# Folding the spectrum of an FFT feed-forward block in another order, in halves and partly on GpSimd, in an eight-core Trainium2 kernel

## The diff under test

The blocks are taken in the order 1, 0, 2, 3 (block 0 has a special first row that is copied in from `wrow`). Each block is loaded and summed in halves, each half with a semaphore of its own. The differences of blocks 1, 2 and 3 move from VectorE to GpSimd, those of block 0 stay. The single-column copies on GpSimd go; VectorE writes one column anew instead (128 x 1). On ScalarE, the table of `y` = 0 comes ahead of the row copies, and the table of `y` = 1 is taken in two pieces between spectrum blocks. The sums of squares for the norm are no longer taken from `gf` right behind each `gX`, but from the rounded plane `gX` later: those of `y` = 0 around block 2, those of `y` = 1 behind the first stage; and the first of the query-weight squares moves behind the first stage too. The load of the query weights waits also for the squares of `gX[0]`.

```diff
@@ -26,6 +26,7 @@
 WS = 256.0
 TINY = 1e-36
 NSLOT = 10
+BLOCKS = (1, 0, 2, 3)
 
 
 NORMS = [(1, 0), (1, 1), (1, 2), (1, 3), (2, 0), (2, 1), (1, 4), (1, 5)]
@@ -241,6 +241,12 @@
         def bank(i):
             return ps_all[:, 512 * i:512 * (i + 1)]
 
+        def fold_half(t, n, h):
+            return wst[t][:, 2048 * n + 1024 * h:2048 * n + 1024 * (h + 1)]
+
+        def sum_count(t, n):
+            return 2 * BLOCKS.index(t) + n + 1
+
         def wqsrc(j):
 
             return (wqB if j < 4 else wqA)[:, 1024 * (j % 4):1024 * (j % 4 + 1)]
@@ -304,23 +310,21 @@
             for n in range(2):
                 sy.dma_start(wst[t][:, 2048 * n:2048 * (n + 1)],
                              d_wf[128 * t:128 * (t + 1), 2048 * n:2048 * (n + 1)]
-                             ).then_inc(m_dw[t], 16)
+                             ).then_inc(m_dw[t, n], 16)
 
         @block.sync
         def _(sy):
-            sy.dma_start(wst[0][:, 0:2048], d_wf[0:128, 0:2048]).then_inc(m_dw[0], 16)
-            sy.dma_start(wst[0][:, 2048:4096], d_wf[0:128, 2048:4096]).then_inc(m_dim, 16)
-            sy_table(sy, 0)
-            for t in range(1, 4):
+            for t in BLOCKS:
                 sy_spectrum(sy, t)
-                if t == 1:
-                    sy_table(sy, 1)
+                if t < 2:
+                    sy_table(sy, 1 - t)
             sy.dma_start(smask[:, :], d_mask.ap()).then_inc(m_dsm, 16)
             sy.wait_ge(m_tu, 2)
             sy.wait_ge(m_tv, 2)
             for g in range(2):
                 sy_load(sy, g)
             sy.wait_ge(m_u, 8)
+            sy.wait_ge(m_gq, 4)
             sy_wq(sy, 0, wqA, 0)
             for g in range(2, 4):
                 sy_load(sy, g)
@@ -454,18 +458,11 @@
             gp.memset(s_ones[:, :], 1.0).then_inc(m_ones, 1)
             gp.memset(sexp[:, 0:1], -0.5).then_inc(m_exp, 1)
             gp.memset(sexp[:, 1:2], 0.5).then_inc(m_exp, 1)
-            for t in range(4):
-                w = wst[t]
-                gp.wait_ge(m_fs, t + 2)
-                gp.tensor_scalar(fold[:, 1024:1025], fold[:, 512:513], 1.0, None,
-                                 op0=ALU.mult).then_inc(m_pt, 1)
-                gp.tensor_scalar(fold[:, 1536:1537], fold[:, 0:1], 1.0, None,
-                                 op0=ALU.mult).then_inc(m_pt, 1)
-                gp.wait_ge(m_fd, t + 2)
-                gp.tensor_scalar(w[:, 0:1], w[:, 2048:2049], 1.0, None,
-                                 op0=ALU.mult).then_inc(m_pt, 1)
-                gp.tensor_scalar(w[:, 512:513], w[:, 2560:2561], 1.0, None,
-                                 op0=ALU.mult).then_inc(m_pt, 1)
+            for t in (1, 2, 3):
+                for n in range(2):
+                    gp.wait_ge(m_fs, sum_count(t, n))
+                    gp.tensor_tensor(fold_half(t, n, 0), fold_half(t, n, 0), fold_half(t, n, 1),
+                                     op=ALU.subtract).then_inc(m_fg, 1)
             gp.wait_ge(m_gy, 8)
             gp.wait_ge(m_dbias, 16)
             gp.tensor_scalar(sbias[:, :], sbias[:, :], 0.5, None,
@@ -683,10 +680,10 @@
             for y in range(2):
                 pe.wait_ge(m_tu, y + 1)
                 pe.wait_ge(m_tv, y + 1)
-                for m in range(2):
+                for pos in range(2):
                     for n in range(2):
-                        step = 2 * m + n
-                        r0 = 2 * n + m
+                        step = 2 * pos + n
+                        r0 = 2 * n + BLOCKS[2 * y + pos] % 2
                         pe.wait_ge(m_gx, 4 * y + step + 1)
                         pe.wait_ge(m_gy, 4 * y + step + 1)
                         for b in range(8):
@@ -905,31 +902,37 @@
                               ps_S[rows, :].rearrange("p (f c) -> p f c", c=64),
                               AF.Copy, scale=ROOT / SPH).then_inc(m_su, 1)
 
-        def sc_table(se, y):
+        def sc_table(se, y, v):
             se.wait_ge(m_dtab[y], 16)
             t3 = tst[:, 4096 * y:4096 * (y + 1)].rearrange("p (t v a) -> p t v a", v=2, a=512)
-            for v, (dst, by, sem_t) in enumerate(((tU, 1.0 / (32.0 * SPL), m_tu),
-                                                  (tV, 1.0 / 4096.0, m_tv))):
-                se.activation(dst[:, 2048 * y:2048 * (y + 1)].rearrange("p (t a) -> p t a", a=512),
-                              t3[:, :, v, :], AF.Copy, scale=by).then_inc(sem_t, 1)
+            dst, by, sem_t = ((tU, 1.0 / (32.0 * SPL), m_tu), (tV, 1.0 / 4096.0, m_tv))[v]
+            se.activation(dst[:, 2048 * y:2048 * (y + 1)].rearrange("p (t a) -> p t a", a=512),
+                          t3[:, :, v, :], AF.Copy, scale=by).then_inc(sem_t, 1)
+
+        def sc_row(se, n):
+            se.wait_ge(m_fs, sum_count(0, n))
+            se.copy(wst[0][0:1, 2048 * n:2048 * (n + 1)],
+                    wrow[0:1, 2048 * n:2048 * (n + 1)]).then_inc(m_row, 1)
 
         def sc_spectrum(se, t, n):
-            i = 2 * t + n
-            se.wait_ge((m_gc, m_gs)[n], 2 * (t + 1))
+            se.wait_ge((m_gc, m_gs)[n], 3 * BLOCKS.index(t) + 3)
             r0 = 2 * n + t % 2
             se.activation(gX[t // 2][:, 1024 * r0:1024 * (r0 + 1)],
                           gf[:, 1024 * n:1024 * (n + 1)], AF.Copy,
                           scale=SPL - 1.0).then_inc(m_gx, 1)
+
+        def sc_spectrum_square(se, x, r0):
+            i = 4 * x + r0
             if i:
                 se.wait_ge(m_gq, i)
-            se.activation(vc[:, :], gf[:, 1024 * n:1024 * (n + 1)], AF.Square,
-                          accum_out=gq[:, i:i + 1]).then_inc(m_gq, 1)
+            se.activation(vc[:, :], gX[x][:, 1024 * r0:1024 * (r0 + 1)].bitcast(F32), AF.Square,
+                          scale=1.0 / (SPL - 1.0), accum_out=gq[:, i:i + 1]).then_inc(m_gq, 1)
 
         def sc_first(se, i):
             x, b = i // 8, i % 8
             se.wait_ge(m_u, i + 1)
             if i == 8:
-                se.wait_ge(m_gs, 8)
+                se.wait_ge(m_gs, 12)
             se.activation(uX[x][:, 512 * b:512 * (b + 1)], bank(b), AF.Copy,
                           scale=SPL - 1.0).then_inc(m_ux, 1)
 
@@ -979,28 +982,31 @@
             se.wait_ge(m_act, 1)
             se.dma_start(wrow[0:1, :], d_wf[512:513, :]).then_inc(m_drow, 16)
             se.wait_ge(m_drow, 16)
-            for n in range(2):
-                se.wait_ge(m_fs, n + 1)
-                se.copy(wst[0][0:1, 2048 * n:2048 * (n + 1)],
-                        wrow[0:1, 2048 * n:2048 * (n + 1)]).then_inc(m_row, 1)
+            sc_spectrum(se, 1, 0)
+            sc_table(se, 0, 0)
+            sc_table(se, 0, 1)
+            sc_spectrum(se, 1, 1)
+            sc_row(se, 0)
+            sc_row(se, 1)
             sc_spectrum(se, 0, 0)
-            sc_table(se, 0)
+            sc_table(se, 1, 0)
             sc_spectrum(se, 0, 1)
-            sc_spectrum(se, 1, 0)
-            sc_spectrum(se, 1, 1)
-            sc_table(se, 1)
+            sc_table(se, 1, 1)
+            for i in range(8):
+                sc_first(se, i)
             sc_spectrum(se, 2, 0)
-            for i in range(4):
-                sc_first(se, i)
+            for r0 in range(2):
+                sc_spectrum_square(se, 0, r0)
             sc_spectrum(se, 2, 1)
-            for i in range(4, 8):
-                sc_first(se, i)
+            for r0 in range(2, 4):
+                sc_spectrum_square(se, 0, r0)
             sc_spectrum(se, 3, 0)
-            sc_square(se, 0, 0)
             sc_spectrum(se, 3, 1)
             for i in range(8, 16):
                 sc_first(se, i)
-            for j in range(1, 4):
+            for r0 in range(4):
+                sc_spectrum_square(se, 1, r0)
+            for j in range(4):
                 sc_square(se, 0, j)
             sc_norm(se, 1, 0)
             sc_planes(se, 1, 0)
@@ -1182,52 +1188,49 @@
                                         ps_S[rows, :].rearrange("p (f c) -> p f c", c=64),
                                         op0=ALU.mult, op1=ALU.add).then_inc(m_sv, 1)
 
-        def ve_sums(ve, t, n0, n1):
-            w4 = wst[t][:, :].rearrange("p (n h c) -> p n h c", n=2, h=2)
-            f3 = fold[:, :].rearrange("p (n c) -> p n c", n=2)
-            if t:
-                ve.wait_ge(m_dw[t], 32)
-                ve.wait_ge(m_gc, 2 * t)
+        def ve_sums(ve, t, n):
+            ve.wait_ge(m_dw[t, n], 16)
+            if BLOCKS.index(t):
+                ve.wait_ge(m_gc, 3 * BLOCKS.index(t))
+            ve.tensor_tensor(fold[:, 1024 * n:1024 * (n + 1)], fold_half(t, n, 0),
+                             fold_half(t, n, 1), op=ALU.add).then_inc(m_fs, 1)
+
+        def ve_differences(ve, n):
+            ve.wait_ge(m_row, n + 1)
+            ve.tensor_tensor(fold_half(0, n, 0), fold_half(0, n, 0), fold_half(0, n, 1),
+                             op=ALU.subtract).then_inc(m_fd, 1)
+
+        def ve_folded(ve, t, n):
+            s = BLOCKS.index(t)
+            done = (m_gc, m_gs)[n]
+            if n:
```

(115 more changed lines are left out.)

## What the kernel has to compute

```python
def _L0_ffn_ref(x, w_freq_real, w_freq_imag, bias):       # D = 1024
    w = jax.lax.complex(w_freq_real, w_freq_imag)          # 1024 x 1024
    x_freq = jnp.fft.fft(x, axis=-1)
    y_freq = jnp.einsum('bnd,do->bno', x_freq, w)
    return jnp.real(jnp.fft.ifft(y_freq, axis=-1)) + bias

def _L0_attn_ref(h, wq):       # 16 heads of 64
    q = (h @ wq) per head; k = v = h per head
    return tril(q @ k^T) @ v   # no softmax

x = L0_attn_hidden_states      # (8, 4096, 1024)
x = x + 0.5 * ffn(layernorm(x))
x = x + attn(layernorm(x))
x = x + 0.5 * ffn(layernorm(x))
```

## Where the time went without the edit

| | before |
|---|---|
| median of 3 runs | 901.06 us (900.63 to 1057.71) |
| profiled execution, its own time | 900.44 us |
| its span (slowest core) | 898.9 us |
| cores, shortest to longest span | 897.4 to 898.9 us |
| PE / DVE / ACT / POOL busy | 96% / 83% / 40% / 31% |
| PE busy, us 0 to 25 / 25 to 40 / 40 to 55 / 55 to 70 | 2.23 / 14.22 / 10.26 / 14.69 us |
| granted TensorE clock, us 25 to 40 / 40 to 45 / 45 to 50 / 50 to 55 / 55 to 70 | 1.00 / 0.77 / 0.50 / 0.70 / 1.00 |
| DMA share, us 0 to 10 / 10 to 35 / 35 to 40 | 0.76 / 0.97 to 1.03 / 0.30 |

### Profiler output for the unedited kernel

How to read it: one execution, slowest core, us unless ns; L and a number is a source line. 1 busy time by engine, 2 the same in 40 slices (tenths; PEclk the granted TensorE clock), 3 DMA queues, 4 the chain that set the end, 5 groups by cost and what they waited for, 6 DMA issues and landing times.

```text
span 898.9 us, 21423 instructions; the slowest of 8 cores (897.4 to 898.9 us)
## 1 busy us (share of the span) xinstructions
PE 861.9 (96%) x7943; PEld 557.6 (62%) x7943; DVE 748.0 (83%) x981; ACT 357.8 (40%) x421; POOL 281.8 (31%) x328
## 2 busy tenths in 40 slices
PE   0889999999999999999999999999999999999998
PEld 0668456666657575756666575757566665767754
DVE  3988999897878879697978788796979787879884
ACT  4676674633333342433333332424333333323320
POOL 1225614343323242423334232413233342311321
PEclk9989999999999999999999999999999999999999
DMA  8846756535446382735565573837444555532514
GB/s 269 271 142 152 201 120 139 96 60 129 96 95 141 72 164 49 145 92 102 95 124 106 95 142 71 165 48 144 93 118 94 120 95 96 95 71 31 136 49 140
DMA packets 214119, 104.74 MB, mean 117 GB/s; under 512 B 201217, under 2 KB 201601, under 8 KB 212993
## 3 DMA queue, kind: packets, MB, share of 16 engines
q1 hardware_dynamic: 214016, 103.37, 53.3%
q10 hardware_dynamic: 2, 0.02, 0.0%
HBM read 36.26 MB, written 16.78 MB: 59 GB/s over the span
## 4 chain that ended last, share of the span: by engine, by line
PE 81%; DVE 7%; issue 4%; ACT 3%; DMA 2%; POOL 2%; SPq 0%; DVEq 0%; ACTq 0%; POOLq 0%
PE ps_D L563 44%; PE ps_D L610 23%; PE ps_P L629 4%; PE ps_O L673 3%; PE ps_O L662 3%; DMA wst<-wf 2%; PE ps_S L644 2%; PE ps_all L697 1%; ACT nb L857 1%; DVE R L1137 1%; PE ps_all L699 1%; PE ps_D L577 1%; DVE bnst L1106 1%; DVE wMY L1269 1%; DVE wQY L1279 1%
## 5 line engine op out<-in xcount | busy, mean ns | idle before, releaser
L450 POOL TENSOR_TENSOR R<-R,sbias 128x1024 f32<-128x1024 f32 x64 | 157.4, 2459 | 257.0 <-DVE sp L1168 123.3
L563 PE MATMUL ps_D<-wMX,pT 128*128 128x512 f16 x976 | 231.1, 380 | 0.5 <-DVE R L1137 0.5
L563 PE MATMUL ps_D<-wMY,pT 128*128 128x512 f16 x976 | 230.6, 379 | 0.0
L563 PEld LDWEIGHTS ps_D<-wMY,pT 128*128 128x128 f16 x976 | 95.5, 98 | 115.1
L563 PEld LDWEIGHTS ps_D<-wMX,pT 128*128 128x128 f16 x976 | 89.4, 98 | 103.1 <-issue 1.8
L610 PE MATMUL ps_D<-qT,wQX 128*128 128x256 f16 x1024 | 133.2, 273 | 0.0
L610 PE MATMUL ps_D<-qT,wQY 128*128 128x256 f16 x1024 | 132.7, 273 | 0.0
L889 ACT ACTIVATE sp<-sc 128x1024 f16<-128x1024 f32 x64 | 67.6, 1057 | 150.3 <-DVE sc L1160 150.3
L1106 DVE BATCH_NORM_STATS2 bnst<-R 128x6 f32<-128x512 f32 x188 | 121.5, 680 | 2.7
L1130 DVE SCALAR_TENSOR_TENSOR tk<-tk,nb 128x1024 f16<-128x1024 f16 x64 | 80.5, 1258 | 49.6 <-ACT tk L872 49.6
L610 PEld LDWEIGHTS ps_D<-qT,wQY 128*128 128x128 f16 x1024 | 100.2, 98 | 11.6
(11 more groups left out here) (115 smaller groups left out, 930.9 us busy)
## 6 DMA issues: line engine op xcount, KB each, us to landing
R<-x SPq DMA_DIRECT2D x32, 512.0 KB, 6.5
out<-R SPq DMA_DIRECT2D x31, 512.0 KB, 3.0
wst<-wf SPq DMA_DIRECT2D x8, 1024.0 KB, 20.8
wqA<-wq SPq DMA_DIRECT2D x12, 512.0 KB, 8.0
tst<-tab SPq DMA_DIRECT2D x2, 1024.0 KB, 17.6
wqB<-wq SPq DMA_DIRECT2D x4, 512.0 KB, 7.5
pT<-tk SPq DMA_TRANSPOSE x65, 4.5
sbias<-bias SPq DMA_DIRECT2D x1, 512.0 KB, 13.0
```

Source lines behind the costliest of these rows:

```text
L450: gp.tensor_tensor(r[:, :], r[:, :], sbias[:, :], op=ALU.add).then_inc(m_b[k], 1)
L563: last = pe.matmul(out[:, :], t[:, 1024 * v + 128 * kb:1024 * v + 128 * kb + 128], w[:, 1024 * kb + 512 * h:1024 * kb + 512 * (h + 1)], st ...
```

## On the chip

Change in run time: +1.4%.

| | before | after |
|---|---|---|
| median | 901.03 us (5 runs) | 912.98 us (5 runs, 912.53 to 914.13) |
| ratio after / before | | 1.0136, 95% interval 1.012 to 1.0152 |
| span of the profiled execution (slowest core) | 898.9 us | 911.0 us |

The account below looks back on a forecast made before the run. Only the first 70 us change, so the 900 us move by that stage's shift: 3.5 us gained at the last `uX`, spent on ScalarE's postponed squares, sum about zero. Predicted 900.6 us, 897.5 to 903.5 us in 8 of 10 cases.

Parts of the forecast that it names:

- That GpSimd is nearly idle here and takes three differences off VectorE: First stage: VectorE loses three differences (four blocks took 9.3 us) to nearly idle GpSimd, about 2.5 us per half there.
- That the last `uX` comes 3.5 us earlier, near 60.7 us: End of the first stage: last `uX` near 60.7 us instead of 64.2 us, although TensorE still idles before its second group.
- That TensorE starts 4 us earlier because the table goes ahead: Before TensorE's first product: 4.8 us of ScalarE copies and square go behind the table; perhaps 4 us earlier start.
- That eight squares, 8.3 us, now come ahead of the normalisation, instead of 4.7 us, and spend the gain: From last `uX` to scales: eight ScalarE squares, 8.3 us, end at 69.0 us against 68.9, spending the 3.5 us gain.
- The way to the other side: First stage: GpSimd's differences stretch, clock stays low, last `uX` no earlier; squares add 3.6 us, 904.7 us; no separate chance given.

## Looking back

### Why the prediction was wrong

The main cause of the 12 us is that GpSimd's differences on SBUF tensors stop VectorE. In the trace of the changed kernel four VectorE operations of 0.69 or 1.22 us took 2.8 to 3.4 us, 8.6 us more in all, each one while a 128 x 1024 difference ran on GpSimd. With these differences cut to one column and nothing else touched, the kernel took 903.15 us instead of 912.98 us, inside the range of the forecast. The second cause is the squares that were moved behind the first stage: with five of them put back ahead, GpSimd's work kept, it took 909.19 us.

Against a kernel that has the differences for nothing, as the forecast had them, GpSimd costs 9.8 us. Against a kernel that does them on VectorE again it costs 5.3 us, and by that count the 12.0 us are 5.3 us for the move to GpSimd, 3.8 us for the squares and 2.9 us for the rest of the change.

- *That GpSimd is nearly idle here and takes three differences off VectorE.* This is the step that failed. The forecast priced the work on GpSimd (about 2.5 us a half; measured 2.34 us alone, 2.8 us on average) and set its price for VectorE at zero. Each half that met VectorE cost VectorE about 2.15 us and saved it 1.22 us. Four of six did: 8.6 us lost for 7.3 us saved, and three of the four stood on the path to TensorE's last two steps. Simply putting the differences back on VectorE gave 907.70 us.
- *That the last `uX` comes 3.5 us earlier, near 60.7 us.* It came at 72.1 us, 7.9 us later than before. With GpSimd's differences at one column it ended at 60.7 to 61.7 us on the eight cores, 1.8 to 3.2 us earlier than on the same cores of the kernel before: the estimate described a kernel in which the work on GpSimd was free. On core 0 the 11.3 us between that run and the changed kernel are 4.6 us of a later start of TensorE's second group of products, 4.0 us of a second wait in it, and about 2.5 us of the lower clock behind that wait.
- *That TensorE starts 4 us earlier because the table goes ahead.* It started 0.6 us earlier (0.4 to 2.5 us core by core), since the first stretched operation (2.83 us for 0.69 us) stood in front of the first plane and so in front of the table. With GpSimd at one column TensorE started at 18.9 to 20.0 us, in the changed kernel at 21.0 to 22.4 us, in the kernel before at 22.2 to 23.6 us. On core 0 about 1 us of the difference to the changed kernel is a second load that landed at 11.1 us instead of 12.2 us, which varies from run to run.
- *That eight squares, 8.3 us, now come ahead of the normalisation, instead of 4.7 us, and spend the gain.* Right in mechanism and nearly in size: 8.8 us instead of 4.7 us, 4.1 us more. In the kernel before, with this part alone, it cost 2.65 us of the total.
- *The way to the other side*, that GpSimd's differences stretch beside a busy VectorE, the last `uX` comes no earlier and the time is 904.7 us. GpSimd's differences did stretch, to 3.45 us, but the harm is that VectorE waits for them, and the last `uX` comes not at the same time but 7.9 us later.

With both losses taken away (differences on VectorE, norm squares ahead) the kernel stood at 1.0032 times the time of before, clear of the noise (1.0019 to 1.0044), so the rest of the change (order of blocks, loads and sums in halves, table ahead), with the differences done in halves on VectorE, cost 2.9 us rather than bringing a gain. That loss lies mostly ahead of the last `uX`. On the slowest core of that run it ended at 66.65 us; in the kernel before with only the squares moved, on the same chip, at 63.35 us. What comes behind it is smaller: the changed kernel loads the query weights 13 us later (first issue at 52.4 us instead of 39.5 us) and the bias behind them, and on one core the first normalisation waited 2.80 us for GpSimd, which had waited for the bias, instead of 1.58 us as in the kernel before; on the slowest core it waited 1.31 us. Which part of the order makes the last `uX` late was not taken apart. In the one-column run the normalisation of the slowest core (5) is 2.1 us later than on the same core before and its end 3.1 us later; where that last microsecond arises was not followed.

### What to carry to other kernels

Before an elementwise operation goes from VectorE to an idle GpSimd, look at what VectorE runs at that moment: beside operations with two SBUF inputs the move costs VectorE nearly the whole length of GpSimd's instruction (about 2.15 of 2.34 us here, for 1.22 us saved); beside an operation with an input in PSUM, or while VectorE waited, it cost nothing here. A group of the profile whose mean differs between two sources of the same shape is the sign to look for. And work that is put off until "later" has to be put where its engine idles: ScalarE stood idle for 6.2 us ahead of block 3, and the squares were put behind it, where the next stage waits for them. Even there what the work waits for counts: a query-weight square put ahead of the last `uX` waited 3.71 us for its load, and the gain was gone.

### What the runs showed of the hardware

- Two-sided exclusion of VectorE and GpSimd on SBUF operands. VectorE's 0.69 us operations took 2.79 to 2.85 us, GpSimd's 2.34 us operation took 3.45 us, and even a 128 x 1 operation of GpSimd took 1.25 us instead of 0.19 us when VectorE had begun a 1.23 us operation on two SBUF tensors. A VectorE operation with one input in PSUM kept its 0.69 us beside GpSimd. The section "Who interferes with whom" of the Trainium skill's page "SBUF — State Buffer" states both; these rows agree.
- After TensorE had waited 8.07 us, the granted clock was 0.50 (1.2 GHz) from 45 to 50 us, and again 0.50 from 60 to 65 us behind a wait of 4.04 us; matmuls started every 0.43 us there and every 0.23 us at full clock. The second stretch cost about 2.5 us, an estimate from these spacings.
